# Moving the pair transfers to the head of SyncE's step, and writing the output group by group

**Profile.** How to read it: one execution, slowest core, us unless ns; L and a number is a source line. 1 busy time by engine, 2 the same in 40 slices (tenths; PEclk the granted TensorE clock), 3 DMA queues, 4 the chain that set the end, 5 groups by cost and what they waited for, 6 DMA issues and landing times.

```text
span 2177.0 us, 23773 instructions
## 1 busy us (share of the span) xinstructions
PE 2003.8 (92%) x7512; PEld 1415.5 (65%) x7512; DVE 1862.0 (86%) x1340; ACT 1613.2 (74%) x1811; POOL 1847.2 (85%) x584
## 2 busy tenths in 40 slices
PE   6899999999999999998999999999999999999997
PEld 2566676666676666766666666667666667666665
DVE  6788988888888889888899888898888898888986
ACT  4677777777877777777777777787777787777875
POOL 0888889888898888898888988889988889888896
PEclk9999999999999999999999999999999999999999
DMA  8877877778777878777787777877777977788871
GB/s 191 188 181 176 200 162 175 168 181 195 178 168 174 180 173 195 163 169 173 176 200 169 174 173 173 192 179 181 173 180 170 205 171 164 172 175 189 184 160 54
DMA packets 287870, 381.31 MB, mean 175 GB/s; under 512 B 109504, under 2 KB 109504, under 8 KB 287488
## 3 DMA queue, kind: packets, MB, share of 16 engines
q1 hardware_dynamic: 286832, 378.20, 77.1%
q10 hardware_dynamic: 912, 1.59, 0.2%
HBM read 345.53 MB, written 17.84 MB: 167 GB/s over the span
## 4 chain that ended last, share of the span: by engine, by line
PE 58%; SPq 16%; POOL 15%; DMA 5%; issue 3%; ACT 2%; DVE 1%; ACTq 0%; POOLq 0%; DVEq 0%
PE z L441 43%; PE z L414 14%; POOL prodl L347 13%; SPq L233 6%; DMA xb<-x_chunks 4%; SPq L213 3%; SPq L221 3%; SPq L226 2%; POOL prod L337 2%; SPq L206 1%; ACT direct L526 1%; PE z L422 1%; SPq L209 1%; POOL pairA L342 1%; PE uz L458 0%
## 5 line engine op out<-in xcount | busy, mean ns | idle before, releaser
L347 POOL TENSOR_TENSOR prodl<-prod,prodh 128x2048 fp32r<-128x2048 f32 x508 | 1763.2, 3508 | 45.0 <-ACT prodh L515 42.3
L441 PE MATMUL z<-prodh,w1Th 128*128 128x512 f32 x2032 | 831.4, 409 | 143.5 <-POOL prodl L347 140.5
L515 ACT CAST prodh<-prod 128x2048 fp32r<-128x2048 f32 x508 | 753.0, 1483 | 265.1 <-PE z L441 156.2
L441 PE MATMUL z<-prodl,w1Th 128*128 128x512 f32 x2032 | 814.7, 401 | 0.0
L441 PE MATMUL z<-prodh,w1Tl 128*128 128x512 f32 x2032 | 812.2, 400 | 0.0
L441 PEld LDWEIGHTS z<-prodh,w1Th 128*128 128x128 f32 x2032 | 396.1, 195 | 311.7 <-POOL prodl L347 170.8
L414 PE MATMUL z<-prod,w0T 128*128 128x512 f32 x1024 | 460.1, 592 | 1.5 <-DVE prod L690 1.5
L441 PEld LDWEIGHTS z<-prodh,w1Tl 128*128 128x128 f32 x2032 | 395.2, 194 | 87.4
L441 PEld LDWEIGHTS z<-prodl,w1Th 128*128 128x128 f32 x2032 | 396.6, 195 | 80.6
L716 DVE TENSOR_TENSOR prodl<-dp,prodh 128x1024 fp32r<-128x1024 f32 x254 | 309.6, 1219 | 135.3 <-ACT prodh L520 135.3
L414 PEld LDWEIGHTS z<-prod,w0T 128*128 128x128 f32 x1024 | 193.6, 189 | 196.7 <-issue 185.0
(11 more groups left out here) (75 smaller groups left out, 815.6 us busy)
## 6 DMA issues: line engine op xcount, KB each, us to landing
xlo<-x_chunks SPq DMA_DIRECT2D x512, 256.0 KB, 6.8
xhi<-x_chunks SPq DMA_DIRECT2D x512, 256.0 KB, 4.6
x<-x_chunks SPq DMA_DIRECT2D x512, 64.0 KB, 2.0
hbs<-direct SPq DMA_DIRECT2D x252, 64.0 KB, 2.8
hbs<-direct SPq DMA_DIRECT2D x126, 128.0 KB, 2.8
x_chunks<-in_r_x_dram SPq DMA_DIRECT2D x132, 64.0 KB, 2.4
xa<-x_chunks SPq DMA_DIRECT2D x128, 64.0 KB, 4.0
xb<-x_chunks SPq DMA_DIRECT2D x128, 64.0 KB, 3.6
```

The source lines that it names most:

```text
L347: nc.gpsimd.tensor_tensor(prodl[:, tiles(n), :], prod1[:, tiles(n), :], prodh[:, tiles(n), :].bitcast(F32), ALU.subtract).then_inc(s_lo[n], 1)
L441: mm = nc.tensor.matmul(z1[:, :], w, p, start=first and t == FIRST[n] and m == 0, stop=last and t == FIRST[n] + COUNT[n] - 1 and m == len( ...
L515: nc.scalar.copy(prodh[:, tiles(n), :], prod1[:, tiles(n), :]).then_inc(s_hi[n], 1)
```

**Starting point.**

| | us |
|---|---|
| median of 3 runs (2167.41 to 2180.2) | 2174.18 |
| profiled execution, its time | 2178.8 |
| profiled execution, its span | 2177.0 |
| TensorE (PE) busy | 2003.8 (92%) |
| VectorE (DVE) busy | 1862.0 (86%) |
| GpSimd (POOL) busy | 1847.2 (85%) |
| ScalarE (ACT) busy | 1613.2 (74%) |
| TensorE idle ahead of the first-pass layer-1 matmuls | 143.5, of it 140.5 for GpSimd's low parts |
| share of the 16 DMA engines taken by the main queue | 77.1% |

**Computes.**

```python
def _cin(x, Ws, bs):              # x: 2048 x 32 x 32 float32
    h, directs = x, []
    for i, (W, b) in enumerate(zip(Ws, bs)):      # W0: 128 x 32*32, W1: 128 x 64*32, W2: 1 x 64*32
        O, H = W.shape[0], h.shape[1]
        z = einsum('bhd,bmd,ohm->bod', h, x, W.reshape(O, H, F))
        z = relu(z + b[None, :, None])
        if i < n_layers - 1:
            h, direct = z[:, :O // 2, :], z[:, O // 2:, :]
        else:
            direct = z
        directs.append(direct)
    return sum(concatenate(directs, axis=1), axis=-1)   # 2048 x 129
```

**Modification.** Each step of SyncE now begins with the copy of the rows of a later chunk and, for the first chunk of a slab, with the eight pair transfers; then follow the spread of hb and the rest as before. The output is transposed, copied and stored once per group of sixteen chunks, a group late, in the bank `uz`; column 128 is stored directly to the output from `z2s`. On ScalarE the three small copies of `second16` are placed in three different steps. Tiles not shown: `z2c`, `z2_rows` and their semaphore are gone, and `w1rot` lies in `v`.

```diff
@@ tiles
-        sums = sb("sums", [P, B])
+        sums = sb("sums", [P, 2, LOAD * CB])
+        outT = sb("outT", [P, 2, O])
@@ SyncE
             def store_z2(g):
                 sp.wait_ge(s_z2s, g + 1)
                 for s in range(SLABS):
-                    sp.dma_start(z2rows[bass.ds(LOAD * g + BUFS * s, BUFS), :],
-                                 z2s[Q * s:Q * s + BUFS, :]).then_inc(s_z2d, 16)
+                    row = (LOAD * g + BUFS * s) * CB
+                    dst = out[row:row + BUFS * CB, O:O + 1].rearrange("(k b) a -> k (b a)", b=CB)
+                    sp.dma_start(dst, z2s[Q * s:Q * s + BUFS, :], allow_slow_non_contiguous=True).then_inc(s_z2d, 16)
+
+            def store_sums(g):
+                sp.wait_ge(s_otc, g + 1)
+                for m in range(2):
+                    row = LOAD * CB * g + P * m
+                    sp.dma_start(out[row:row + P, 0:O], outT[:, m, :]).then_inc(s_out, 16)
 
             def step(g, s, k):
+                if c + 7 < NC:
+                    sp.wait_ge(s_rows, 16 * (c + 7 - BUFS) + 16)
+                    if c + 8 < NC:
+                        copy_rows(c + 8, 0, s_rows)
+                if k == 0 and (i + 1 < NS):
+                    sp.wait_ge(s_p16, i + 1)
+                    load_pairs(i + 1)
                 if 1 <= c < NC - 1:
                     spread_hb(c + 1, (k + 1) % BUFS)
                 if c + 3 < NC:
                     sp.wait_ge(s_xps, c + 3)
                     load_x4(c + 3)
                 if c + 7 < NC:
-                    sp.wait_ge(s_rows, 16 * (c + 7 - BUFS) + 16)
-                    if c + 8 < NC:
-                        copy_rows(c + 8, 0, s_rows)
                     sp.wait_ge(s_rep, 16 * c + 48)
                     repeat_rows(c + 7)
...
                 if c + 2 < NC:
                     sp.wait_ge(s_p1["R"], c + 1)
                     load_hi(c + 2, k)
-                if k == 0 and (i + 1 < NS):
-                    sp.wait_ge(s_p16, i + 1)
-                    load_pairs(i + 1)
...
+                if k == 1 and s == 1 and (g >= 1):
+                    store_sums(g - 1)
...
-            sp.dma_start(z2c[0:last, :], z2rows[0:last, :]).then_inc(s_z2c, 16)
-            sp.wait_ge(s_z2s, NG)
-            for s in range(SLABS):
-                sp.dma_start(z2c[last + BUFS * s:last + BUFS * s + BUFS, :],
-                             z2s[Q * s:Q * s + BUFS, :]).then_inc(s_z2c, 16)
-
-            sp.wait_ge(s_otc, 5)
-            sp.dma_start(out.rearrange("(p j) o -> p j o", j=CB), outT[:, :, :]).then_inc(s_out, 16)
-            sp.wait_ge(s_out, 16)
+            store_sums(NG - 1)
+            store_z2(NG - 1)
+            sp.wait_ge(s_out, 32 * NG)
+            sp.wait_ge(s_z2d, 16 * SLABS * NG)
@@ TensorE
             def layer2_u(i, g, s):
                 pe.wait_ge(s_h2, BUFS * i + BUFS)
                 if s == 0 and (g >= 1):
-                    pe.wait_ge(s_z2, g)
+                    pe.wait_ge(s_otc, g)
...
+            def transpose_sums(g, bank):
+                pe.wait_ge(s_sum, LOAD * (g + 1))
+                for m in range(2):
+                    mm = nc.tensor.transpose(bank[:, P * m:P * m + P], sums[:, g % 2, P * m:P * m + P], ident[:])
+                mm.then_inc(s_ot, 1)
...
                 unit("Q", c)
+                if k == 3 and s == 0 and later:
+                    pe.wait_ge(s_z2, g)
+                    transpose_sums(g - 1, uz)
                 unit("S", c, last=True)
@@ ScalarE
+            def copy_sums(g, bank):
+                act.wait_ge(s_ot, g + 1)
+                if g >= 1:
+                    act.wait_ge(s_out, 32 * g)
+                nc.scalar.copy(outT[:, :, :].rearrange("p m o -> p (m o)"), bank[:, 0:2 * O]).then_inc(s_otc, 1)
...
                 out1(c - 1, (k - 1) % BUFS, i + (k - 1) // BUFS)
+                if k == 0 and s == 1 and (g >= 1):
+                    copy_sums(g - 1, uz)
                 if c + 1 < NC:
                     out0(c + 1, (k + 1) % BUFS)
                 cast_dp("C", c)
-                if k == 2 and pairs:
-                    second16(i + 1, 0)
                 if c + 2 < NC:
                     copy_x(c + 2)
+                if k == 0:
+                    second16(i, 2)
+                elif k >= 2 and pairs:
+                    second16(i + 1, k - 2)
                 cast("Q", c)
...
-                if k == 2 and pairs:
-                    second16(i + 1, 1)
                 cast("S", c)
-                if k == 2 and pairs:
-                    second16(i + 1, 2)
@@ VectorE
-            for m in range(4):
-                dve.wait_ge(s_ot, m + 1)
-                nc.vector.tensor_copy(outT[:, 4 * m:4 * m + 4, 0:O],
-                                      BANKS[m].rearrange("p (j o) -> p j o", o=O)).then_inc(s_otc, 1)
```

More of the change, by code:

```diff
@@ L89, in cin_kernel @@
         w16flat = dflat[:, (F // 2 + 1) * F:(F // 2 + 1) * F + BUFS * (P + 1)]
-        w1rot = sums[:, 0:2 * F * F].rearrange("p (a r i) -> p a r i", a=2, i=F)
-        outT = prod1flat[:, 0:CB * (O + 1)].rearrange("p (j o) -> p j o", o=O + 1)
+        w1rot = v[:, :, :].rearrange("p s n -> p (s n)").rearrange("p (a r i) -> p a r i", a=2, i=F)
         w1T32 = xlo[:, BUFS - 1, :, :].rearrange("p t n -> p (t n)").rearrange("p (t o) -> p t o", o=O)
@@ L103, in cin_kernel @@
         z2s = sb("z2s", [P, CB])
-        z2c = sb("z2c", [P, CB])
         qsel = small[:, 3:3 + Q]
@@ L161, in cin_kernel @@
         s_z2d = sem("z2_stored")
-        s_z2c = sem("z2_placed")
         s_sum = sem("sums_ready")
@@ L168, in cin_kernel @@
         xc = nc.dram_tensor("x_chunks", [NC, 2 * F, C], F32).ap()
-        z2rows = nc.dram_tensor("z2_rows", [NC, CB], F32).ap()
         x_in = r_x.rearrange("(c b) f d -> c f b d", b=CB)
@@ L308, in _ @@
             chunks(step)
-            last = LOAD * (NG - 1)
-            sp.wait_ge(s_z2d, 16 * SLABS * (NG - 1))
-            sp.dma_start(z2c[0:last, :], z2rows[0:last, :]).then_inc(s_z2c, 16)
-            sp.wait_ge(s_z2s, NG)
-            for s in range(SLABS):
-                sp.dma_start(z2c[last + BUFS * s:last + BUFS * s + BUFS, :],
-                             z2s[Q * s:Q * s + BUFS, :]).then_inc(s_z2c, 16)
-            sp.wait_ge(s_otc, 5)
-            sp.dma_start(out.rearrange("(p j) o -> p j o", j=CB), outT[:, :, :]).then_inc(s_out, 16)
-            sp.wait_ge(s_out, 16)
+            store_sums(NG - 1)
+            store_z2(NG - 1)
+            sp.wait_ge(s_out, 32 * NG)
+            sp.wait_ge(s_z2d, 16 * SLABS * NG)
         @block.gpsimd
@@ L380, in bank_tiles @@
             return TBANKS[g % 2][:, P * a:P * b].rearrange("p (t o) -> p t o", o=O)
-        BANKS = [z1[:, :], dp[:, 0, :], h1[0][:, :], h1[1][:, :]]
         @block.tensor
@@ L494, in _ @@
             layer2_u(NS - 1, NG - 1, SLABS - 1)
+            transpose_sums(NG - 1, h1[0])
             layer2_sum(NG - 1)
-            pe.wait_ge(s_sum, NC)
-            sv = sums[:, :].rearrange("o (p j) -> o j p", j=CB)
-            for m in range(4):
-                for j in range(4):
-                    mm = nc.tensor.transpose(BANKS[m][:, P * j:P * j + P], sv[:, 4 * m + j, :], ident[:])
-                mm.then_inc(s_ot, 1)
         @block.scalar
@@ L647, in _ @@
             out1(NC - 1, BUFS - 1, NS - 1)
+            copy_sums(NG - 1, h1[0])
             out2(NG - 1)
-            act.wait_ge(s_z2c, 16 + 16 * SLABS)
-            nc.scalar.copy(outT[:, :, O:O + 1], z2c[:, :].rearrange("p (j a) -> p j a", a=1)).then_inc(s_otc, 1)
         @block.vector
@@ L732, in reduce @@
                 dve.wait_ge(s_z1r, c + 1)
-                nc.vector.tensor_reduce(sums[:, bass.ds(c * CB, CB)],
+                n, g = c % LOAD, c // LOAD
+                if n == 0 and g >= 2:
+                    dve.wait_ge(s_ot, g - 1)
+                nc.vector.tensor_reduce(sums[:, g % 2, CB * n:CB * n + CB],
                                         direct[:, k, :].rearrange("o (b d) -> o b d", d=D), AX_X,
```

**Outcome.** Change in run time: -8.9%.

The kernel after takes 1982.01 us (median of 4, 1979.61 to 1983.01), the one before 2174.7 us (median of 4). The ratio is 0.9114, 95% interval 0.9086 to 0.9142: 193 us less, against 124 forecast, and outside the range of 2008 to 2110 us.

A forecast was written before the change was run, and what follows sets the result against it. No engine was taken as full; one wait per slab, GpSimd's for xb, couples them. 2174 less 124 (31 slabs times 4) less 4 gives about 2046, stated as 2050 us with a little added; range 2008 to 2110.

The forecast's parts named there:

- Where the pairs go, the wait goes: GpSimd's pair product, each slab: with pair transfers at the head of SyncE's step, its xb wait of about 7 us ends.
- About 5 us a slab are on offer, and I expect 4: Each slab: GpSimd's first subtraction could start about 5 us earlier; 4 us remain, 31 times, 124 us in all.
- The way to the 4 us: Each slab: hbs starts 2.9 us later, ScalarE's cast ends about 1059.1 us; the first subtraction had started at 1064.2.
- VectorE's 58.2 us of busy time: VectorE, each slab: it needs 58.2 us and its hb products come later, so 4 of 5 us were expected.
- At the end about 4 us less: Kernel end: z2c loads, column 128's copy and the output transfer give way to four small stores, about 4 us less.
- The way to the other side: Every slab: late hbs delays ScalarE and VectorE, GpSimd waits for casts, 1 us net loss, about 2205 us; slower 0.07.

**Why the prediction was wrong in its size.**

**The main cause.** In the kernel before, SyncE issued the eight pair transfers of a slab last in its step, behind the wait for the first-layer output and behind `hbs`, `x`, the rows and `xhi`. That closed a loop, once in every slab: TensorE ends layer 0, ScalarE reads it, 11.6 us of issues follow, 2.9 us until the last `xb` lands, 1.3 us of product and 4.5 us of GpSimd's first subtraction, and only then TensorE goes on, 21 us after that layer 0 (1047.6 to 1068.8 us), while it had work for some 17. The chain of the kernel before shows it: start us, us, what.

```profile
1001.99 12.60 PE z L441 x42
...
1047.35 0.24 PE z L422
...
1047.62 0.70 ACT direct L526
...
1048.33 0.52 SPq L226
...
1059.93 2.91 DMA xb<-x_chunks
...
1062.92 1.29 POOL prod L337
1064.21 4.50 POOL prodl L347
...
1068.76 11.40 PE z L441 x42
```

With only the pair transfers, and the wait for the rows that they read, put ahead of the spread of hb, the kernel took 1984.36 us against 2179.39 (ratio 0.9108); the whole change takes 1982.01 us against 2174.7 (0.9114). The forecast had the wait that had to go and the direction. It did not follow the loop through to what TensorE would then need.

**Where the pairs go, the wait goes: right.** The forecast said that GpSimd's wait of about 7 us a slab for `xb` ends. It went from 265.3 us to 44.9, and those are the two at the start.

**"About 5 us a slab are on offer, and I expect 4": the step that failed.** From the product of the third slab to that of the last there are 29 slabs: 125.8 to 2058.5 us before, 118.2 to 1862.5 after. So a slab took 66.6 us and takes 60.1, and the gain is 6.5 us, not 4. TensorE's rows say what it is made of. From the profiled execution before to the one after, TensorE's idle time went from 173.2 to 40.0 us, which is 133 us or 4.3 a slab, and its busy time from 2003.8 to 1937.8 us, which is 66 us or 2.1 a slab. Together that is the whole difference of the two spans, 199 us. The forecast's 4 us are about the idle part; the busy part it put at nothing.

That busy part is for the most part the clock: from 100 us on, 285 matmuls of layer 1 in the kernel before were issued at the lower clock, 0.43 us apart in place of 0.23, which is 57 us, and in the kernel after none was. The forecast priced TensorE's pauses only as idle time. Behind a pause of 4 us the matmuls started 0.43 us apart in place of 0.23, at the lower of the two clocks; 42 matmuls took 11.4 and 12.6 us in two slabs of the kernel before, and 9.75 us in the kernel after, in whose chain this line stands:

```profile
1013.15 9.75 PE z L439 x42
```

The granted clock went from 0.962 to 0.997, and TensorE's busy time fell by 66 us with the same 7512 matmuls. The Trainium skill, in "TensorE: Matmul & The Clock Gate", section "HAM oscillation — how this bites in real kernels", describes the same pattern: a wait for data between bursts lets the clock drop, and each burst then begins slow. The trace agrees, with the granted clock of 0.66 in the 4 us from 1070 us.

The way to the 4 us missed too, so that they come near the 4.3 is luck. The forecast started `hbs` 2.9 us later and moved GpSimd's first subtraction up by 5 us. Measured, `hbs` starts 1.3 to 2.3 us after its input is ready in 23 of 30 slabs (4.1 to 5.1 us in the 7 with the stores of column 128 ahead of it), and the first subtraction begins 10.7 us after the last matmul of layer 0 began, where it was 17.7 (medians of the 30 slabs): 7 us earlier. But the forecast took that start as the time that counts. What counts is when TensorE wants the result, and there GpSimd now has some time in hand: 0.9 us in a tight slab (done at 1087.8 us, wanted at 1088.7), 2.3 us in the one before it. TensorE's idle time for GpSimd's low parts is 6.4 us in the whole run.

The right sum would have asked what TensorE needs: a chunk without waits took it 14.63 us (10.97 + 3.43 + 0.23 in the chain of the kernel before), four of them and 1.0 us for layer 2 make 59.5 us, and the measured slab is 60.1. VectorE's 58.2 us of busy time, which the forecast named as a reason for caution, stayed below that, and so did GpSimd's 58.9 (16 subtractions of 3.52 us and two smaller instructions of 1.3), but neither by much.

How much of the gain is the clock's? Sixteen idle matmuls in the pause of the kernel before, its order unchanged, brought the granted clock to 0.997 and made it 24 us faster, in spite of 113 us of added work. So at least 24 us lay in the low clock alone, and by the fall of TensorE's busy time at most 66; the fillers themselves may have cost some of the difference, and no run separates that. With the clock cured the wait for the pairs was still 249.5 us, and GpSimd's share of the chain that ended last went from 15% to 32%: most of the gain needs the order.

**"At the end about 4 us less": not to be told from nothing.** From the last product to the end it is 118.5 us before and 115.3 after. But with only the output part changed the kernel took 2172.65 us, ratio 1.000 with an interval of 0.9986 to 1.0014, some 3 us either way; and with only SyncE's order changed it took 1981.87 us, the whole gain.

**The way to the other side,** that the late `hbs` turns GpSimd's freed time into waits for casts, did happen in small: GpSimd's wait for ScalarE's casts rose from 42.3 to 62.5 us. TensorE felt little of it, with its 6.4 us. With the pairs issued just behind the spread of hb, that hb was no longer late, but GpSimd's wait for `xb` rose from 44.9 to 73.8 us, the copy of the next chunk's hb waited about 2 us, and the kernel took 1990.79 us, 9 us more than the kernel after. So giving hb precedence costs more than it saves.

**What limits now.** The same sixteen matmuls a slab, put into the kernel after, cost 104 of their 113 us (one execution). TensorE has almost no slack left.

**What to carry to other kernels.**

When a wait is taken off an engine, don't price it by how early that engine could start again; work out the period of each engine without waits, take the longest, and let the forecast fall between that and the first obstacle found. In a queue that issues in order, a transfer whose input has long been ready shouldn't stand behind a wait for a fresh result: that ties its start to the very engine that it will hold up a chunk later, and makes a loop of it. And a repeated pause of TensorE can cost more than its length (here 4.3 us of idle time a slab came with 2.1 us of slower matmuls), so look at the granted clock in small windows behind it before the sum is made.

**What was not expected of the hardware.**

Added matmuls made a kernel faster: 496 of them in TensorE's pauses raised the granted clock from 0.962 to 0.997 and took 24 us from 2174. And the slow stretch need not begin with the first matmul behind the pause: after 4.02 us idle, at 1068.8 us, the second and third still start 0.33 and 0.23 us after the one before them, and only then does the distance grow to 0.39 and 0.43 us. A slab earlier, after 5.47 us idle, it does begin at once: the second starts 0.59 us after the first and the next ones 0.42 to 0.43 us apart, and the granted clock was at 0.88 already in the window of 998 to 1002 us, in which TensorE was idle.

The same 381 MB now move in less time, at a mean of 193 GB/s in place of 175 and with the main queue's share of the 16 engines at 84.6% in place of 77.1%, and still the pair transfers, which had left GpSimd 6.8 us idle in a slab, leave it none. The time from issue to landing of `xlo` went only from 6.8 to 7.2 us, though it rose from 2.4 to 7.7 us for the row copies, for which nothing waits long. With the pairs at the head and the row copy left in its old place it stayed at 2.4 us.
